# Shared expert to expert tiles: four expert weights in SyncE's queue ahead of the first turned products, no other queue beside the turns

## The chip, the core and the metric

The kernel runs on one core of a Trainium2 chip. The metric is the device time of one execution in microseconds (us). TensorE is PE here, VectorE DVE, ScalarE ACT, GpSimd POOL, SyncE SP; "SPq" and "ACTq" are the instructions with which SP and ACT issue DMAs. DMAs issued by SP run in the profile's queue q1, those of ACT in q10, those of POOL in q0.

## The reference

Two decoder layers on x (8 x 256 rows of 512). Each has an attention over a context and a feed-forward part. The change lies almost wholly in the last part, a mixture of experts with one shared expert:

```python
def _L1_ffn_ref(hidden_states, gate_w, w1, w2, sw1, sw2, sw3):
    x = hidden_states.reshape(-1, H)                      # 2048 x 512, layer-normed
    scores = softmax(x @ gate_w.T)                        # 8 experts
    topk_w, topk_idx = lax.top_k(scores, 2)
    topk_w = topk_w / (topk_w.sum(-1, keepdims=True) + 1e-20)
    cw = zeros((T, 8)).at[arange(T)[:, None], topk_idx].add(topk_w)
    for w1e, w2e, cwe in experts:                         # hidden width 352
        g, u = jnp.split(x @ w1e, 2, axis=-1)
        moe += cwe[:, None] * (silu(g) * u @ w2e)
    shared = (silu(x @ sw1.T) * (x @ sw2.T)) @ sw3.T
    return moe + shared
...
x = x + _L1_ffn_ref(_layernorm(x), ...)
```

## The kernel before, in words

All matrix products work on pairs of f16 halves (a high and a low part). The eight experts' weights are split into such halves earlier and kept in DRAM (`split_w`); the SBUF region `experts` has eight slots of 2176 KB each, and `HOME` says which expert lies in which slot. Slots 0 and 1 share their memory with `xn_all` (the rows that are scattered), others with the shared expert's weights (`sw_split`) and inputs, so an expert can be loaded only once what lay there is done with. Experts 0 and 1 are loaded early, in small parts (`load_part`).

The last third of the program has three stages.

**Routing and the scatter.** DVE works out for each row its two slots in `sorted_x`, a DRAM buffer in which the rows of one expert stand together, padded to 39 tiles of 128 rows (`SLOTS`). Each row of `xn_all` is 514 words: 512 of data, the row's number (`ID`) and its weight (`WEIGHT`). POOL scatters the 16 tiles once for each row's first expert (c = 0) and once for the second (c = 1), 32 indirect DMAs (L589). Between them DVE puts the second expert's weights into `xn_all` (`row_weights(1)`, L1586); it waits for the landing of all 16 scatters of c = 0 first.

**The shared expert.** PE runs it over four groups (m = 0 to 3) of four tiles: `shared_up(m)` (three `up_chunk`s, L863) and `shared_down(m)` (L878). ACT and DVE make the hidden products between (L1141, L1499, L1149, L1506), and DVE adds the result to `x_res` (`shared_add`, L1557, semaphore `d_acc`). On DVE the order is: products 4 and 5, then `row_weights(1)`, then `shared_add(0)`, then products 6, 7 and so on. POOL stores each group's `x_res` to the output (L599), after its last scatter.

**The tiles.** For tile i, PE runs `tile_up(i)` (L918, L919: 48 matmuls on `xgT`, the turned rows of the tile), ACT and DVE make the hidden product in two halves (`th_parts`), SP turns it by a DMA transpose into `thT` (`turn_hidden`, L482), and PE runs `tile_down(i)` (L936, 9 matmuls). PE's order is up(0), up(1), up(2), down(0), up(3), down(1), up(4) and so on: one up and one down in each step. SP also turns the rows (`turn_rows`, L476, three buffers) out of `sorted_x`. The two extra words of all rows come into `tail` with one DMA of 4992 small pieces (L485), issued ahead of the first turn. ACT scales the down product by the row's weight (L1179), and POOL adds it to the output with indirect DMAs (L614).

What sets the order is a program written out by hand for each engine, with semaphores between them; SP issues its DMAs in the order of its program, and a wait on SP holds all behind it. In front of `turn_hidden(0)`, SP has the tail, `turn_rows(0)` to `(2)`, and experts 2 and 3 (L489). ACT issues experts 4 and 5 when the shared expert's last up product is out (L1162), and experts 6 and 7 when its last sum is (`d_acc`, L1189). POOL lets PE use the pairs in order (`experts_in_order`).

At the program's start, DVE takes the statistics of the first batch of rows when POOL says that all inputs of this batch are there (`batches_loaded`, L521 and L1206).

Of the kernel before, what the change touches and what calls it, by code (L numbers as in the profile page):

```python
# [5 lines left out]
def build_decoder_pair(nc, x_in, ctx_in, ctxT_in, mask_in, ffn_in, scales_in, dscale_in, wh_in, whT_in, wg_in, wo_in,  # L6
# [5 lines left out]
    P = 128  # L12
# [29 lines left out]
    with ctx_stack as top:  # L42
# [204 lines left out]
        a_shift, a_one, mask_row_loaded = sem("a_shift"), sem("a_one"), sem("mask_row_loaded")  # L247
        a_xnT_psum, a_xnT = (sem("a_" + n, 1) for n in ("xnT_psum", "xnT"))
# [6 lines left out]
        out_stored = sem("out_stored")  # L255
# [29 lines left out]
        d_scattered = sem("d_scattered")  # L285
# [7 lines left out]
        tail_loaded = loads[5]  # L293
# [6 lines left out]
        def x_turns(i):  # L300
            return loaded_inputs(2) + 16 * (i // XR) + 16
# [7 lines left out]
        e23_loaded, e45_loaded, e67_loaded = ring_loaded  # L309
# [39 lines left out]
        def loaded_inputs(b):  # L349
            return 48 if b else 32  # L350
# [5 lines left out]
        HOME = [5, 6, 0, 1, 2, 3, 4, 7]  # L356
        RING_DONE = 16 * (FC // RAW)

        def expert_weights(e):
            return (experts[:, HOME[e], :].rearrange("p (k u) -> p k u", k=KC), split_w[e].rearrange("k p u -> p k u"))  # L360

# [4 lines left out]
        def _(sp):  # L366
# [7 lines left out]
            for b in range(BATCH):  # L374
                sp.dma_start(x_res[:, ROWT * b:ROWT * (b + 1), :], xv[b]).then_inc(loads[b], 16)
# [82 lines left out]
            def load_part(e, k, s):  # L458
                to, weights = expert_weights(e)
                sp.dma_start(to[:, k, s * UNIT:(s + 1) * UNIT], weights[:, k, s * UNIT:(s + 1) * UNIT]).then_inc(loads[e], 16)  # L460
# [33 lines left out]
            sp.wait_ge(out_stored, 16 * GROUPS * len(outs))  # L494
# [5 lines left out]
        def _(pool):  # L500
# [1202 lines left out]
```

## Time and profile before

| | us |
|---|---|
| median of 3 runs | 900.46 (899.19 to 901.45) |
| the profiled execution's own time | 901.0 |
| its span, first to last instruction | 899.2 |
| PE busy | 818.7 (91% of the span) |
| DVE, ACT, POOL busy | 465.5, 300.4, 250.5 |
| mean granted clock of TensorE, as a share of 2.4 GHz | 0.967 |

The execution of the profile takes 1.8 us more than its span, and 0.5 us more than the median. PE is the engine to read: where it is busy through a stage, the stage takes what its matmuls take; where it is idle, the row of the instruction after the gap says what it waited for. The granted clock shows whether PE, when busy, ran at 2.4 GHz (1.00) or at 1.2 GHz (0.50). In the page's 40 slices of 22.5 us, PE is busy for 30% of the one from 652 to 674 us and for 70% of the one from 584 to 607; the others below 90% are the first, the last and four with 70 or 80%.

### The profile page before, as it was taken

The page shows a single profiled execution, that of the slowest core. Times are in us where ns is not written, and L with a number is a line of the kernel's source. Part 1 is how long each engine was busy: PE and PEld are TensorE (multiplying, and loading weights), DVE is VectorE, ACT ScalarE, POOL GpSimd, SP SyncE. Part 2 cuts the span into 40 slices and gives each one's busy share as a digit, 9 for nine tenths or more (in the row PEclk, how much of TensorE's full clock was granted, in tenths as well). Part 3 has the DMA queues.
Part 4 walks back from the last instruction along what each step waited for, and adds up shares of the span by engine and source line. Part 5 has one row for each costly group of instructions (what it writes and reads, how often), then busy time and mean ns, then how long its engine had stood idle before and what let it go on. Part 6 is the DMA issues. An engine that isn't in the chain of part 4 may idle for free. (4 is left out here: it accounts for less than half of the span.)

```text
span 899.2 us, 12666 instructions
## 1 busy us (share of the span) xinstructions
PE 818.7 (91%) x4191; PEld 432.8 (48%) x4191; DVE 465.5 (52%) x843; ACT 300.4 (33%) x466; POOL 250.5 (28%) x234
## 2 busy tenths in 40 slices
PE   4997899999999999999989989979939999999993
PEld 2654444444444444865434435534524555555551
DVE  3788688487778775633379887623311221111110
ACT  2654344355455454531022223111012333222221
POOL 1100000010011000000167751365104555555564
PEclk9999899999999999999989999989967999999997
DMA  9932121669889886690248787447997899999984
GB/s 306 381 112 102 36 83 36 216 204 273 214 253 248 237 245 225 213 340 1 99 93 183 180 182 219 175 180 217 356 377 115 124 139 124 140 130 128 135 122 56
DMA packets 190090, 161.82 MB, mean 180 GB/s; under 512 B 141265, under 2 KB 155345, under 8 KB 190034
## 3 DMA queue, kind: packets, MB, share of 16 engines
q1 hardware_dynamic: 172976, 129.31, 54.8%
q0 software_dynamic: 14944, 22.85, 13.3%
q10 hardware_dynamic: 2114, 8.92, 2.6%
q8 instruction: 36, 0.59, 0.3%
q14 instruction: 20, 0.16, 0.1%
HBM read 71.11 MB, written 57.35 MB: 143 GB/s over the span
## 5 line engine op out<-in xcount | busy, mean ns | idle before, releaser
L699 PE MATMUL bank<-xT,wq 128*128 128x512 f16 (+1 forms) x768 | 175.0, 382 | 2.6 <-DVE xT L1276 2.6
L614 POOL DMA_INDIRECT out<-xn,tail x78 | 121.1, 1553 | 122.7 <-DMA out<-xn,tail 38.6
L918 PE MATMUL bank<-experts,xgT 128*128 x468 | 142.2, 317 | 2.2 <-DMA xgT<-sorted_x 2.2
L919 PE MATMUL bank<-experts,xgT 128*128 x468 | 142.2, 317 | 0.0
L699 PEld LDWEIGHTS bank<-xT,wq 128*128 128x128 f16 x768 | 75.4, 98 | 95.1 <-DVE xT L1276 3.5
L1626 DVE SCALAR_TENSOR_TENSOR th<-bank,tg 128x352 f32<-128x352 f32 x39 | 20.5, 525 | 154.3 <-ACT tg L1168 154.3
L936 PE MATMUL bank<-experts,thT 128*128 x351 | 84.1, 386 | 16.2 <-DMA thT<-th_parts 15.1
L515 POOL TENSOR_SCALAR vareps<-meanvar 128x4 f32<-128x4 f32 x8 | 1.8, 228 | 294.0 <-DVE meanvar L1260 294.0
L712 PE MATMUL bank<-wq,fT_hi 128*128 128x512 f16 x192 | 72.8, 379 | 6.9 <-DVE fT_lo L1326 3.7
L712 PE MATMUL bank<-wq,fT_lo 128*128 128x512 f16 x192 | 72.8, 379 | 0.0
L863 PE MATMUL bank<-xT,sw_split 128*128 128x512 f16 (+1 forms) x288 | 65.5, 389 | 6.1 <-DVE hp L1499 6.1
L1168 ACT ACTIVATE tg<-bank 128x352 f32<-128x352 f32 x39 | 18.1, 463 | 131.0 <-PE bank L919 128.1
L1321 DVE SCALAR_TENSOR_TENSOR fused<-bank,scales,silu 128x512 f32<-128x512 f32 x48 | 35.7, 745 | 49.9 <-issue 36.3
L918 PEld LDWEIGHTS bank<-experts,xgT 128*128 128x128 f16 x468 | 46.3, 99 | 30.3 <-issue 3.1
L936 PEld LDWEIGHTS bank<-experts,thT 128*128 128x128 f16 x351 | 34.7, 99 | 54.4 <-issue 19.4
L919 PEld LDWEIGHTS bank<-experts,xgT 128*128 128x128 f16 x468 | 46.3, 99 | 27.4
L821 PE MATMUL bank<-wgo_hi,zT 128*128 128x512 f16 x128 | 43.5, 403 | 10.0 <-DMA zT<-z_parts 9.8
L1036 ACT ACTIVATE silu<-bank,scales 128x512 f32<-128x512 f32 x48 | 32.9, 685 | 51.4 <-PE bank L699 51.1
L863 PEld LDWEIGHTS bank<-xT,sw_split 128*128 128x128 f16 (+1 forms) x288 | 31.2, 110 | 38.7 <-DVE hp L1499 6.6
L1310 DVE SCALAR_TENSOR_TENSOR unit_split<-unit_f,unit_split 128x1088 f16<-128x1088 f32 x36 | 46.2, 1284 | 5.1 <-ACT unit_split L1031 5.1
L1047 ACT ACTIVATE fT_hi<-fused 128x512 f16<-128x512 f32 x48 | 30.0, 625 | 47.8 <-DVE fused L1321 47.8
L1031 ACT ACTIVATE unit_split<-unit_f 128x1088 f16<-128x1088 f32 x36 | 39.8, 1106 | 18.4 <-DMA unit_f<-in_experts 18.3
(197 smaller groups left out, 1243.9 us busy)
## 6 DMA issues: line engine op xcount, KB each, us to landing
unit_f<-in_experts SPq DMA_DIRECT2D x36, 544.0 KB, 4.8
split_w<-unit_split SPq DMA_DIRECT2D x36, 544.0 KB, 3.7
sorted_x<-pad_row SPq DMA_DIRECT2D x3, 3341.0 KB, 25.6
raw<-in_ffn SPq DMA_DIRECT2D x12, 768.0 KB, 4.5
experts<-split_w ACTq DMA_DIRECT2D x4, 2176.0 KB, 26.1
experts<-split_w SPq DMA_DIRECT2D x16, 272.0 KB, 3.2
experts<-split_w SPq DMA_DIRECT2D x2, 2176.0 KB, 22.7
x_res<-in_x SPq DMA_DIRECT2D x8, 512.0 KB, 10.1
```

The lines of the kernel that those rows point to most:

```text
L614: pool.indirect_dma_start(o, bass.IndirectOffsetOnAxis(tail[:, i, 0:1], 0), ty[:, i % YR, half[h]], None, compute_op=ALU.add,).then_inc(t_ ...
L699: last = pe.matmul(bank[at][:], wq[:, c, (t * KC + k) * P:(t * KC + k + 1) * P], part[:, k, bass.ds(g * GW, GW)], start=(k == 0 and part i ...
L712: last = pe.matmul(bank[4 + i][:], part[:, c % FR, i * P:(i + 1) * P], wq[:, c, 2 * DIM:QW], start=(c == 0 and part is fT_hi), stop=(c == ...
L821: last = pe.matmul(bank[4 + t % 2][:], zT[:, t % 2, part * KC + k, :], w[:, 1, k, :], start=(k == 0 and n == 0), stop=(k == KC - 1 and n = ...
L863: last = pe.matmul(bank[at][0:rows, :], w1_part(w, k, t * HID + c * P, rows), part[:, k, m * GW:(m + 1) * GW], start=(k == 0 and i == 0), ...
L918: pe.matmul(bank[2 * half][:, 0:HID], rows, experts[:, home, at:at + HID], start=first, stop=end)
L919: last = pe.matmul(bank[2 * half + 1][:, 0:HID], rows, experts[:, home, at + HID:at + 2 * HID], start=first, stop=end)
L936: last = pe.matmul(bank[4][:], thT[:, half, part * 3 + c, :], block[:, :, w, 2 * HID + c * P:2 * HID + (c + 1) * P], start=(c == 0 and n = ...
L1031: act.activation(unit_split[:, slot, 0, :], unit_f32[:, slot, :], ACT.Copy, scale=WS).then_inc(u_hi, 1)
L1036: act.activation(silu[:, slot, :], bank[slot][:], ACT.Silu, scale=gscale[:, c:c + 1]).then_inc(b_silu, 1)
L1310: dve.scalar_tensor_tensor(unit_split[:, slot, 1, :], unit_f32[:, slot, :], WS, unit_split[:, slot, 0, :], ALU.mult, ALU.subtract).then_in ...
L1321: dve.scalar_tensor_tensor(fused[:, c % 2, :], bank[2 + slot][:], uscale[:, c:c + 1], silu[:, slot, :], ALU.mult, ALU.mult).then_inc(b_fus ...
```

## The change

- **Scatter.** The scatters count on two semaphores, one for tiles 0 to 7 and one for 8 to 15. The second experts' weights are written by POOL itself, eight tiles at a time, in its own program between the scatters. DVE's wait and its `row_weights(1)` are gone.
- **Tail.** `turn_rows(i)` issues the transpose and then a small DMA for this tile's two extra words, on the same semaphore (which now counts 32 per tile). The single tail DMA is gone.
- **Experts.** ACT loads experts 2 and 3 after the last up product. SP loads 4 and 5 behind `turn_rows(2)`, waits for the shared expert's last sum, and loads 6 and 7; then it goes on to `turn_hidden(0)`. `HOME` and DVE's table of slots (four operations more) follow. ACT has no load left beside the tiles.
- **Stores.** SP stores groups 0 and 1 of the output, ahead of its wait for the scatter; POOL keeps groups 2 and 3.
- **Start.** DVE's statistics of batch 0 wait for its rows alone (`first_rows_loaded`). ACT's `power_above` for weight block 7 comes after `copy_probsT(7)`.

The core of the diff:

```diff
+        SG = 8
+        scattered = [sem(f"scattered{i}") for i in range(TILES // SG)]
...
-        HOME = [5, 6, 0, 1, 2, 3, 4, 7]
+        HOME = [5, 6, 2, 3, 0, 1, 4, 7]
...
+            for m in range(GROUPS - 2):
+                sp.wait_ge(d_acc, done(d_acc, m * GT + GT - 1))
+                store_group(sp, m, out_stored)
+
             def turn_rows(i):
                 if i >= XR:
                     sp.wait_ge(t_gu, i - XR + 1)
-                sp.dma_start_transpose(xgT[:, i % XR], sorted_x[i * P:(i + 1) * P, 0:DIM].bitcast(F16)).then_inc(x_loaded[i % XR], 16)
+                rows = sorted_x[i * P:(i + 1) * P, :]
+                sp.dma_start_transpose(xgT[:, i % XR], rows[:, 0:DIM].bitcast(F16)).then_inc(x_loaded[i % XR], 16)
+                sp.dma_start(tail[:, i, :], rows[:, DIM:ROW]).then_inc(x_loaded[i % XR], 16)
...
-            sp.wait_ge(d_scattered, 16 * TOP_K * TILES)
-            sp.dma_start(tail[:], sorted_x.rearrange("(i p) w -> p i w", p=P)[:, :, DIM:ROW]).then_inc(tail_loaded, 16)
+            for i in range(TILES // SG):
+                sp.wait_ge(scattered[i], 16 * SG * TOP_K)
             for i in range(XR):
                 turn_rows(i)
-            for e in (2, 3):
-                sp.dma_start(*expert_weights(e)).then_inc(e23_loaded, 16)
+            for e in (4, 5):
+                load_expert(sp, e, 1, e45_loaded)
+            sp.wait_ge(d_acc, done(d_acc, TILES - 1))
+            for e in (6, 7):
+                load_expert(sp, e, 1, e67_loaded)
             for i in range(SLOTS):
                 turn_hidden(i)
                 if i + XR < SLOTS:
                     turn_rows(i + XR)
...
             for c in range(TOP_K):
-                pool.wait_ge(d_weighted, c + 2)
                 for t in range(TILES):
                     at = c * TILES + t
+                    if c and t % SG == 0:
+                        pool.wait_ge(scattered[t // SG], 16 * SG)
+                        pool.tensor_scalar(xn_all[:, t:t + SG, WEIGHT].bitcast(F32),
+                                           slot_f32[:, TOP_K + c, t:t + SG].unsqueeze(2), 1.0 / WS, None,
+                                           ALU.mult).then_inc(d_weighted, 1)
+                    if t % SG == 0:
+                        pool.wait_ge(d_weighted, 2 + (t // SG + 1 if c else 0))
                     pool.indirect_dma_start(
                         sorted_x, bass.IndirectOffsetOnAxis(slot_u32[:, at:at + 1], 0), xn_all[:, t, :], None,
-                    ).then_inc(d_scattered, 16)
+                    ).then_inc(scattered[t // SG], 16)
...
             act.wait_ge(d_up_ps, 3 * GROUPS)
-            for e in (4, 5):
-                act.dma_start(*expert_weights(e)).then_inc(e45_loaded, 16)
+            for e in (2, 3):
+                load_expert(act, e, 1, e23_loaded)
...
             act.wait_ge(d_acc, done(d_acc, TILES - 1))
-            for e in (6, 7):
-                act.dma_start(*expert_weights(e)).then_inc(e67_loaded, 16)
             tile_silu(0)
...
-                dve.wait_ge(batches_loaded, b + 1)
+                if b:
+                    dve.wait_ge(batches_loaded, b + 1)
+                else:
+                    dve.wait_ge(first_rows_loaded, 16)
...
-            dve.wait_ge(d_scattered, 16 * TILES)
-            row_weights(1)
             shared_add(0)
```

SP's queue from the last rows of the stage ahead to the first turned products, before (`xn_all` is loaded for the scatter, `xgT` are turned rows, `thT` turned hidden products):

```order
L456 DMA row_store<-row_parts 128x1024
L472 DMA xn_all<-row_store 128x16x1024
L485 DMA tail<-sorted_x 128x39x2
L476 DMA_TRANSPOSE xgT<-sorted_x 128x8x128 x3
L489 DMA experts<-split_w 128x4x2176 x2
L482 DMA_TRANSPOSE thT<-th_parts 128x6x128
```

The same stretch of SP's queue now:

```order
L467 DMA row_store<-row_parts 128x1024
L483 DMA xn_all<-row_store 128x16x1024
L370 DMA out<-x_res 128x4x256 x4
L492 DMA_TRANSPOSE xgT<-sorted_x 128x8x128
L493 DMA tail<-sorted_x 128x2
...
L365 DMA experts<-split_w 128x4x2176 x4
L499 DMA_TRANSPOSE thT<-th_parts 128x6x128
```

The stores of two groups stand ahead of the turned rows, each turn has a small DMA behind it, and four experts instead of two stand ahead of the first turned product.

DVE's program around the second experts' weights, before (`hp` and `hT_lo` are hidden products 4 and 5 of the shared expert, `x_res` the sum of group 0):

```order
L1499 SCALAR_TENSOR_TENSOR hp<-bank,hg 96x512
L1506 TENSOR_TENSOR hT_lo<-hp,hT_hi 96x512
L1586 TENSOR_SCALAR xn_all<-slot_f 128x16
L1557 SCALAR_TENSOR_TENSOR x_res<-bank,x_res 128x512 x4
L1499 SCALAR_TENSOR_TENSOR hp<-bank,hg 128x512
```

The same place now:

```order
L1534 TENSOR_TENSOR hT_lo<-hp,hT_hi 128x512
L1527 SCALAR_TENSOR_TENSOR hp<-bank,hg 96x512
L1534 TENSOR_TENSOR hT_lo<-hp,hT_hi 96x512
L1585 SCALAR_TENSOR_TENSOR x_res<-bank,x_res 128x512 x4
L1527 SCALAR_TENSOR_TENSOR hp<-bank,hg 128x512
```

The write into `xn_all`, with the wait ahead of it, has left DVE's program, and the sum of group 0 follows the hidden products directly.

## Rows read from the trace of the kernel before

**Rows 1.** Busy time by stage: window, PE, PEld, DVE, ACT, POOL, clock, DMA, GB/s.

```profile
640.00:660.00 20.00, 17.68 (x105) 9.95 (x102) 5.46 (x9) 2.44 (x5) 3.06 (x5) 0.99 1.03 411
660.00:680.00 20.00, 6.41 (x18) 2.61 (x19) 0.56 (x1) 1.21 (x2) 1.94 (x2) 0.50 1.06 299
720.00:760.00 40.00, 40.00 (x242) 23.46 (x241) 7.58 (x14) 11.81 (x22) 22.45 (x15) 1.00 0.96 136
```

**Rows 2.** Timeline of PE, shared expert and first tiles: start, us, instruction, idle before.

```profile
600.30 6.01 PE L863 MATMUL bank<-xT,sw_split 128*96 128x512 f16 x16 [6.07 <-DVE hp L1499]
...
657.36 0.31 PE L919 MATMUL bank<-experts,xgT 128*128 x1
671.42 4.02 PE L936 MATMUL bank<-experts,thT 128*128 x9 [13.74 <-DMA thT<-th_parts]
677.61 0.47 PE L918 MATMUL bank<-experts,xgT 128*128 x1 [2.17 <-DMA xgT<-sorted_x]
...
684.13 2.10 PE L936 MATMUL bank<-experts,thT 128*128 x9
...
689.65 2.11 PE L936 MATMUL bank<-experts,thT 128*128 x9
```

**Rows 3.** Waits between 560 and 700 us: in total, times, longest.

```profile
DVE xn_all L1586 <- DMA sorted_x<-xn_all,slot_u: 17.1, 1, 17.1
```

**Rows 4.** Short windows around PE's two gaps, for the granted clock (columns as in rows 1).

```profile
600.00:603.00 3.00, 2.70 (x7) 1.37 (x8) 1.61 (x4) 1.74 (x3) 2.32 (x3) 0.50 0.46 175
603.00:606.00 3.00, 3.00 (x11) 1.52 (x10) 0.62 (x1) 0.52 (x1) 2.39 (x3) 0.65 0.63 233
...
683.00:686.00 3.00, 3.00 (x16) 1.49 (x15) 0.58 (x2) 0.98 (x2) 0.00 (x0) 0.90 0.04 5
```

**Rows 5.** Timeline of POOL: the first and last of 16 scatters of c = 1.

```profile
597.54 0.95 POOL L589 DMA_INDIRECT sorted_x<-xn_all,slot_u  x1 [2.80 <-DVE xn_all L1586]
...
616.68 0.96 POOL L589 DMA_INDIRECT sorted_x<-xn_all,slot_u  x1 [0.30 <-issue]
```

**Rows 6.** Timeline of SP's queue: when it issues, and how long.

```profile
620.62 11.28 SPq L476 DMA_TRANSPOSE xgT<-sorted_x  x3
631.95 1.13 SPq L489 DMA_DIRECT2D experts<-split_w  x2
652.87 1.33 SPq L482 DMA_TRANSPOSE thT<-th_parts  x1
...
692.05 1.21 SPq L482 DMA_TRANSPOSE thT<-th_parts  x1
```

**Rows 7.** Timeline of ACT: its two issues of expert weights.

```profile
632.18 1.00 ACTq L1162 DMA_DIRECT2D experts<-split_w  x2
647.70 1.03 ACTq L1189 DMA_DIRECT2D experts<-split_w  x2
```

**Rows 8.** Issue to landing: expert 6, 7, first thT, a thT and xgT at 693, tail.

```profile
experts<-split_w ACTq DMA_DIRECT2D x1, 2176.0 KB, 23.4
experts<-split_w ACTq DMA_DIRECT2D x1, 2176.0 KB, 28.8
thT<-th_parts SPq DMA_TRANSPOSE x1, 18.4
thT<-th_parts SPq DMA_TRANSPOSE x1, 2.8
xgT<-sorted_x SPq DMA_TRANSPOSE x1, 4.7
tail<-sorted_x SPq DMA_DIRECT2D x1, 39.0 KB, 10.0
```

**Rows 9.** Timeline of DVE in the first batches, with the idle time before.

```profile
6.76 1.29 DVE L1206 BATCH_NORM_STATS2 stats<-x_res 128x6 f32<-128x512 f32 x2 [1.81 <-POOLq L521]
...
24.18 1.29 DVE L1206 BATCH_NORM_STATS2 stats<-x_res 128x6 f32<-128x512 f32 x2 [2.64 <-POOLq L521]
...
33.54 0.69 DVE L1219 TENSOR_REDUCE rowmax<-bank 128x2 f32<-128x512 f32 x1 [1.58 <-PE bank L646]
```

More of the change, by code:

```diff
@@ L349, in loaded_inputs, with load_expert, store_group @@
         def loaded_inputs(b):
-            return 48 if b else 32
+            return 48 if b else 16
         def inside(t):
             return not isinstance(t, int) or 0 <= t < TILES
-        HOME = [5, 6, 0, 1, 2, 3, 4, 7]
+        HOME = [5, 6, 2, 3, 0, 1, 4, 7]
         RING_DONE = 16 * (FC // RAW)
-        def expert_weights(e):
-            return (experts[:, HOME[e], :].rearrange("p (k u) -> p k u", k=KC), split_w[e].rearrange("k p u -> p k u"))
+        def load_expert(engine, e, pieces, signal):
+            to = experts[:, HOME[e], :].rearrange("p (k s u) -> p s k u", k=KC, s=pieces)
+            weights = split_w[e].rearrange("k p (s u) -> p s k u", s=pieces)
+            for s in range(pieces):
+                engine.dma_start(to[:, s], weights[:, s]).then_inc(signal, 16)
+        def store_group(engine, m, signal):
+            for h, o in enumerate(outs):
+                columns = slice(h * DIM // len(outs), (h + 1) * DIM // len(outs))
+                engine.dma_start(o[0:TOK, :].rearrange("(t p) d -> p t d", p=P)[:, m * GT:(m + 1) * GT, :],
+                                 x_res[:, m * GT:(m + 1) * GT, columns]).then_inc(signal, 16)
         block = top.enter_context(nc.Block())
@@ L374, in _ @@
             for b in range(BATCH):
-                sp.dma_start(x_res[:, ROWT * b:ROWT * (b + 1), :], xv[b]).then_inc(loads[b], 16)
+                sp.dma_start(x_res[:, ROWT * b:ROWT * (b + 1), :], xv[b]).then_inc(loads[b] if b else first_rows_loaded, 16)
                 sp.dma_start(ctxT[:, :, b * CTX:(b + 1) * CTX], tv[b]).then_inc(loads[b], 16)
@@ L458, in load_part @@
             def load_part(e, k, s):
-                to, weights = expert_weights(e)
-                sp.dma_start(to[:, k, s * UNIT:(s + 1) * UNIT], weights[:, k, s * UNIT:(s + 1) * UNIT]).then_inc(loads[e], 16)
+                part = slice((2 * k + s) * UNIT, (2 * k + s + 1) * UNIT)
+                sp.dma_start(experts[:, HOME[e], part], split_w[e, k, :, s * UNIT:(s + 1) * UNIT]).then_inc(loads[e], 16)
             parts_left = [(e, k, s) for e in range(2) for k in range(KC) for s in range(2)]
@@ L493, in _ @@
                     turn_rows(i + XR)
-            sp.wait_ge(out_stored, 16 * GROUPS * len(outs))
+            sp.wait_ge(out_stored, 16 * (GROUPS - 2) * len(outs))
+            sp.wait_ge(last_stored, 16 * 2 * len(outs))
             for h in range(len(outs)):
@@ L1014, in _ @@
                     exponentials(s + 1)
-                if 0 <= s < BATCH:
+                if 0 <= s < BATCH - 1:
                     power_above(s)
+            power_above(BATCH - 1)
             def split_hi(g, s, n=0):
@@ L1599, in _ @@
             home, need = (tile_facts[:, n] for n in range(2))
-            place(dve.tensor_scalar(late[:], tile_expert[:], 6.5, 2.0, ALU.is_gt, ALU.mult))
-            place(dve.tensor_scalar(home, tile_expert[:], 1.5, 7.0, ALU.is_lt, ALU.mult))
-            place(dve.tensor_tensor(home, home, late[:], ALU.add))
-            place(dve.scalar_tensor_tensor(home, tile_expert[:], -2.0, home, ALU.add, ALU.add))
+            place(dve.tensor_scalar(home, tile_expert[:], 1.5, 5.0, ALU.is_lt, ALU.mult))
+            place(dve.tensor_tensor(home, home, tile_expert[:], ALU.add))
+            for above_expert, step in ((3.5, -4.0), (5.5, 2.0), (6.5, 2.0)):
+                place(dve.tensor_scalar(late[:], tile_expert[:], above_expert, step, ALU.is_gt, ALU.mult))
+                place(dve.tensor_tensor(home, home, late[:], ALU.add))
             place(dve.tensor_scalar(late[:], tile_expert[:], 3.5, 1.0, ALU.is_gt, ALU.add))
```

38 lines of the change are left out of this document (17 added, 21 removed).

## The prediction

> **What bounds the kernel now.** I read the page's busy times first, then PE's windows by stage, then PE's timeline at the two places where it is idle, and from there what it waits for. In the tile loop PE is busy 40.00 of 40 us at full clock [rows 1], one step taking 689.65 - 684.13 = 5.52 us [rows 2]. So a gain must come from ahead of the loop, where PE loses time twice.
>
> The first loss is in the shared expert: PE stands for 6.07 us until 600.30 and waits for a hidden product of DVE [rows 2]. DVE is late because it waited 17.1 us for the scatter to land before it wrote `xn_all` [rows 3]. PE then runs at 1.2 GHz: the clock is 0.50 up to 603 and 0.65 in the next 3 us [rows 4], that is 2.1 us of those at half. So 2.7 + 2.1 = 4.8 us are run at half clock, and 2.4 lost.
>
> The second loss is at the first tiles. PE ends `tile_up(2)` at 657.68 and waits 13.74 us for the first `thT`; after the down product it waits 2.17 us for `xgT` of tile 3 [rows 2]. The clock is 0.50 all through 660 to 680 [rows 1] and 0.90 in 683 to 686 [rows 4], so half until 683.6. From 671.42 to 683.6 PE is busy for 12.2 - 2.2 = 10.0 us and loses 5.0. The cause is DMA: the first `thT` is issued at 652.87 [rows 6] and lands 18.4 us later, where one in the loop takes 2.8 [rows 8]. In 640 to 660 the DMA engines are full, with 411 GB/s [rows 1], by experts that SP issued at 631.95 [rows 6] and ACT at 632.18 and 647.70 [rows 7].
>
> **The change part by part.**
>
> *Scatter and weights.* DVE's wait and write go. Products 6 and 7 then follow in time, and PE goes from its up products into the next without a stop: -6.07 - 2.4 = **-8.5 us** to the end of the shared expert. What is late next there is nothing that I see, since DVE's wait was the only releaser of that gap. POOL takes over the write in two pieces; the gap of 2.80 us ahead of its 17th scatter [rows 5] shrinks to the write itself. POOL's small operations are not costed closely: the two of them have up to 2.8 us of cover in that gap. I take the scatter to end 1.5 us earlier (bounds 0 and 2.8). Four more DVE operations on the slot table, under 1 us, lie under PE's first down group and up products.
>
> *Stores of groups 0 and 1.* They go from POOL, after its last scatter at 616.68 [rows 5], to SP. SP now stands behind two sums of DVE there; the second belongs to a down group of PE that ends some 30 us before the shared expert does, and so ahead of the scatter's end. Nothing else is due on SP in that time, so I cost them at nothing; were that sum late, every turn and the loads of experts 4 and 5 would be late with it.
>
> *Tail.* Before, three turns took 11.28 us to issue behind the large tail DMA [rows 6], and SP issued experts 2 and 3 only at 631.95. Now the turns start at about 618.5, and each takes about 1.3 us of issue plus a small DMA, so SP comes to experts 4 and 5 at about 623.5. ACT comes to 2 and 3 when the last up product is out, 632.18 - 8.5 = 623.7. So the big loads start **8.4 us earlier** on both queues.
>
> *The first turned product.* It is now last in one queue behind four experts. When does it land? Lower bound: 6 x 2176 KB and the two late stores (8 tiles of 128 x 512 words, 2048 KB) are 15.47 MB, at 411 GB/s 37.6 us, from 623.5 to 661.1, and 2.8 for the turn: 663.9. Upper bound: the last expert landed at about 648.1 + 28.8 = 676.9 [rows 7, 8]; shifted by 8.4 that is 668.5, and with 2.8 for the turn 671.3. In the second number two turns are counted that ran beside ACT's last experts and now come behind. I take **667.5**, the middle. PE would be ready for it at 657.68 - 8.5 = 649.2. Its idle time is 18.3 us where it was 13.74: **+4.6 us**. So half of the 8.5 us is given back here: an earlier PE meets a load that has moved earlier by as much, but the turn must let all of it pass.
>
> The Trainium skill ("DMA: Bandwidth & Descriptors", section "Where 436 GB/s comes from") holds that transfers between DRAM and SBUF are bound at about 358 GB/s by the DRAM side. The trace does not agree, with its 411 GB/s [rows 1]. By the page's figure the loads would take 43.2 us, the turn would land 5.6 us later than I take it, and the time would be 896.6.
>
> *The second wait.* `xgT` of tile 3 follows the first `thT` in a queue with nothing beside it. At 693 such a pair lands within about 3 us of each other (issue 1.2 us apart, 2.8 and 4.7 to landing [rows 6, 8]), and the down product takes 4.02 at half clock [rows 2]. So it is there: **-2.2 us**.
>
> *The clock after the gap.* Before, PE stood once more in the low stretch. Without that I take the stretch after the first gap, 4.8 us at half [rows 4], for a loss of 2.4 instead of 5.0: **-2.6 us** (bounds 0 and -2.6, since this gap is longer than that one).
>
> *The loop.* The small DMA per tile adds one issue to SP, which issues two turns of 1.2 to 1.3 us in 5.52. The turns land 2.8 and 4.7 us after issue, about 5 us before PE needs them. Nothing on the path.
>
> *Start.* DVE's first statistics can begin up to 1.81 us earlier [rows 9]. But the fourth batch's still wait for their data until 24.18 [rows 9], so PE's early lead gets through only where DVE waits for PE, as the 1.58 us at 33.54 [rows 9]. I take **-0.8** (bounds 0 and -1.8). ACT's moved `power_above` lies beside PE's last readout, for which DVE's next split waits anyway; without that cover it would cost one pass of ACT over a block.
>
> Sum: -8.5 + 4.6 - 2.2 - 2.6 - 0.8 = **-9.5 us**. The profiled execution's 901.0 becomes 891.5 (span 889.7), and the median, 0.5 lower, **891.0**.
>
> **The rivals.**
>
> *One queue alone is slower than two (slower than before).* Place: after experts 2 and 3 are in, SP's queue moves 6 and 7 alone. If one queue had only half of 411 GB/s, their 4.46 MB would take 21.7 us instead of 10.8, and the turn would land at 678.4: +10.9, which gives 901.9, and 904.5 if the clock stays low as long as before. It decides from a landing at 677 on. Against it: experts 6 and 7 landed at 671.1 and 676.9 [rows 7, 8], 2.23 MB in 5.8 us out of ACT's queue while SP's carried only turns.
>
> *The tail comes back in the loop.* If its 10.0 us [rows 8] are paid in 39 parts on the path, 36 steps pay 0.26 us each, +9.3: 900.3. For it: the DMA share is 0.96 in the loop [rows 1]. Against: PE has no idle time there and the turns have margin.
>
> *The turn does not wait for the experts.* If DMAs in one queue were not served in order, it would be issued at 652.87 - 8.5 = 644.4 and land at 647.2, before PE is ready: -8.5 - 13.7 - 2.2 - 5.0 - 0.8 = -30.2, or 870. Against: 18.4 us for the first turn, behind experts in the same queue [rows 6, 8].
>
> *The loads run below 411 GB/s.* In 660 to 680, with turns between the experts, 299 GB/s were moved [rows 1]. At 355, the mean of the two, the 15.47 MB take 43.6 us instead of 37.6: +6.0, or 897.0, still a gain. Against it: 640 to 660 is the stretch with only experts and stores, as the new one is.
>
> **How the numbers follow.** Forecast 0.72; slower loads 0.05; early turn 0.05; tail in the loop 0.09; slow single queue 0.09. What a measurement of this kernel can tell from no change is about 0.3%, 2.7 us, so "same" is 897.8 to 903.2. Faster: 0.72 + 0.05 + 0.05 = 0.82. Same: the tail's 0.09 and 0.02 of the single queue, 0.11. Slower: the single queue's other 0.07. The range takes the bounds of the unknown terms: turn at 663.9 (-3.6) and the start's last 1.0 give 886.4; turn at 671.3 (+3.8), no clock gain (+2.6) and no start gain (+0.8) give 898.2. So 886 to 898.5.
>
> **What would show it.** Right: no gap of PE ahead of 600, and the last shared product at about 638 (less the start's gain); experts on both queues from about 623.5; one gap of about 18 us before the first down product, none before tile 3; steps of 5.52 us as before. Wrong: a first `thT` much before 664 or after 671, a step longer than 5.52, turned rows that hold up the first tile, or a new wait of POOL between the scatters that delays the turns.

## The result, and the profile after

| | before | after |
|---|---|---|
| median, us | 900.29 (20 runs, 896.11 to 909.29) | 896.07 (20 runs, 893.56 to 899.9) |
| the profiled execution's own time | 901.0 | 895.46 |
| its span | 899.2 | 893.7 |
| mean granted clock | 0.967 | 0.976 |

The ratio is 0.9961, with a 95% interval of 0.9948 to 0.9975. So the kernel is faster, by 4.2 us between the medians (3.5 by the ratio), where 9.5 were forecast. The two profiled executions differ by 5.5 us, since that of before lies 0.7 us above its median and that of after 0.6 below.

The windows of after, with the columns of [rows 1]:

```profile
580.00:600.00 20.00, 20.00 (x94) 9.26 (x93) 8.48 (x18) 3.95 (x7) 15.11 (x17) 1.00 0.73 256
...
640.00:660.00 20.00, 13.61 (x86) 8.11 (x83) 4.07 (x7) 2.43 (x5) 1.56 (x3) 0.97 1.02 416
660.00:680.00 20.00, 9.59 (x40) 4.70 (x41) 1.08 (x2) 1.80 (x4) 3.29 (x2) 0.60 0.88 236
...
720.00:760.00 40.00, 40.00 (x242) 23.48 (x241) 7.59 (x14) 11.81 (x22) 22.66 (x15) 1.00 0.89 132
```

The gap ahead of 600 is gone: PE is busy for 20.00 of 20 us there, at full clock. The loop is as before, 40.00 of 40. What is left is one gap, seen in PE's timeline (rows as in [rows 2]):

```profile
670.41 4.02 PE L961 MATMUL bank<-experts,thT 128*128 x9 [16.80 <-DMA thT<-th_parts]
...
678.62 2.11 PE L961 MATMUL bank<-experts,thT 128*128 x9
...
684.14 2.11 PE L961 MATMUL bank<-experts,thT 128*128 x9
```

No row between the first two waits for `xgT`, so the second wait of [rows 2] is gone. From the second down product to the end of the span it is 893.7 - 678.62 = 215.08 us, before 899.2 - 684.13 = 215.07. SP's queue, as in [rows 6] (in the merged rows of four stores and four experts lie waits of SP for sums of DVE, 13.0 us in that of the experts):

```profile
589.19 24.32 SPq L370 DMA_DIRECT2D out<-x_res  x4
622.55 1.25 SPq L492 DMA_TRANSPOSE xgT<-sorted_x  x1
...
629.19 15.80 SPq L365 DMA_DIRECT2D experts<-split_w  x4
648.80 14.05 SPq L499 DMA_TRANSPOSE thT<-th_parts  x1
```

All of this is shifted against the forecast. POOL's first scatter shows by how much. It began at 574.13 before; this is the first one after, with the last one as in [rows 5]:

```profile
578.71 1.26 POOL L616 DMA_INDIRECT sorted_x<-xn_all,slot_u  x1 [23.95 <-issue]
...
619.27 0.97 POOL L616 DMA_INDIRECT sorted_x<-xn_all,slot_u  x1 [0.30 <-issue]
```

4.58 us are lost before this part of the program begins, and the place is at the very start. DVE before (the row ahead of the first of [rows 9]) and ACT before:

```profile
3.73 1.22 DVE L1281 TENSOR_SCALAR maskbias<-mask_row 1x2048 bf16<-1x2048 uint8 x1 [3.73 <-DMA mask_row<-in_mask]
```

```profile
1.08 0.54 ACTq L1006 DMA_DIRECT2D mask_row<-in_mask  x1
1.72 1.28 ACT L981 ACT_TABLE_LOAD   x1 [1.72 <-POOL minus_least L502]
```

The same of after:

```profile
10.06 1.21 DVE L1309 TENSOR_SCALAR maskbias<-mask_row 1x2048 bf16<-1x2048 uint8 x1 [10.06 <-DMA mask_row<-in_mask]
11.20 1.26 DVE L1234 BATCH_NORM_STATS2 stats<-x_res 128x6 f32<-128x512 f32 x2
```

```profile
4.51 0.54 ACTq L1033 DMA_DIRECT2D mask_row<-in_mask  x1
5.14 1.28 ACT L1008 ACT_TABLE_LOAD   x1 [5.14 <-DMA x_res<-in_x]
14.24 1.52 ACT L1008 ACTIVATE xn<-x_res,shift,rstd 128x512 f32<-128x512 f32 x2 [7.81 <-DVE shift L1242]
```

The change also has a line that the list in "The change" leaves out: a wait of ACT for the first rows, ahead of ACT's DMA of the mask row. That DMA is issued at 4.51 instead of 1.08 and lands at 10.06 instead of 3.73. DVE's first instruction needs the row, so the statistics of batch 0, which were to begin earlier, begin at 11.20 instead of 6.76.

Put in the forecast's own terms, from the spans of the two profiles:

| stretch | forecast | after | worked out from |
|---|---|---|---|
| start, to the first scatter | -0.8 | +4.6 | 578.71 - 574.13 |
| from there to PE being ready for the first `thT` | -8.5 | -8.6 | (670.41 - 16.80 - 578.71) - (657.68 - 574.13) |
| the wait for it | +4.6 | +3.1 | 16.80 - 13.74 |
| first to second down product (second wait and clock) | -4.8 | -4.5 | (678.62 - 670.41) - (684.13 - 671.42) |
| from there to the end | 0 | 0.0 | 215.08 - 215.07 |
| sum | -9.5 | -5.5 | before rounding; 893.7 - 899.2 |

### The profile page after: what moved, and what is told of

It is laid out like the page before. It is cut to its first block and busy times, and to the rows that moved or that the text cites. A ratio compares the mean times of both kernels' runs of the same rounds, so it can differ in the third digit from the quotient of the medians.

```text
span 893.7 us, 12712 instructions
## 1 busy us (share of the span) xinstructions
PE 814.6 (91%) x4191; PEld 431.4 (48%) x4191; DVE 466.2 (52%) x846; ACT 300.2 (34%) x466; POOL 250.4 (28%) x232
## 5 line engine op out<-in xcount | busy, mean ns | idle before, releaser
L943 PE MATMUL bank<-experts,xgT 128*128 x468 | 140.7, 314 | 0.0
L944 PE MATMUL bank<-experts,xgT 128*128 x468 | 140.6, 314 | 0.0
L888 PE MATMUL bank<-xT,sw_split 128*128 128x512 f16 (+1 forms) x288 | 63.0, 379 | 0.0
L846 PE MATMUL bank<-wgo_hi,zT 128*128 128x512 f16 x128 | 43.0, 399 | 10.2 <-DMA zT<-z_parts 10.0
```

What stands on the lines that cost most here:

```text
L846: last = pe.matmul(bank[4 + t % 2][:], zT[:, t % 2, part * KC + k, :], w[:, 1, k, :], start=(k == 0 and n == 0), stop=(k == KC - 1 and n = ...
L888: last = pe.matmul(bank[at][0:rows, :], w1_part(w, k, t * HID + c * P, rows), part[:, k, m * GW:(m + 1) * GW], start=(k == 0 and i == 0), ...
L943: pe.matmul(bank[2 * half][:, 0:HID], rows, experts[:, home, at:at + HID], start=first, stop=end)
L944: last = pe.matmul(bank[2 * half + 1][:, 0:HID], rows, experts[:, home, at + HID:at + 2 * HID], start=first, stop=end)
```

## The experiments

The theory: the start costs 4.6 us by the mask row behind ACT's wait, and the rest came as forecast. Rivals: the start is chance, and the loss belongs to the scatter or the tiles. The kernels below ran on several chips, each beside runs of the kernel before on its own chip. The medians of before were 899.54 us (for the mask row moved, the start alone, the scatter alone, and experts 6 and 7 on ACT), 899.65 (the old start, scatter and tail, and the first two kernels that load 6 and 7 in the loop), 900.55 (scatter, tail and stores, and POOL's later wait) and 899.09 (eighths and spaced). The ratio is to those runs, with its 95% interval. Kernels of different chips are best compared by their distance from their own.

### The start

**ACT's wait behind the mask row's DMA**

```diff
-            act.wait_ge(first_rows_loaded, 16)
 ...
             act.dma_start(mask_row[:], mask_in.unsqueeze(0)).then_inc(mask_row_loaded, 16)
+            act.wait_ge(first_rows_loaded, 16)
```

> The changed kernel with one line moved: ACT's new wait for the first batch's rows stands behind its DMA of the mask row instead of ahead of it. Theory (the start): in the changed kernel ACT issues the mask row at 4.51 us instead of 1.08, it lands at 10.0 behind SP's inputs instead of 3.7, and DVE's first instruction needs it, so everything begins 4.4 us late. Then this kernel is 4.4 to 5.5 us faster than the changed one: about 891, DVE's first statistics near 5 us, PE's first matmul near 10, the first load of experts near 623.5, the first thT landing near 666. Rival (the 4.4 us come from the order of inputs or from the clock, not from this wait): no faster than the changed kernel, 896.

Measured: 892.65 us (891.43 to 893.5), ratio 0.9918 (0.9889 to 0.9946). That is 6.9 us below before, where the change is 4.2 below. The first scatter began at 574.64. By the same table its terms are +0.5, -8.6, +5.2, -5.5 and +0.2. One moved line takes the start's loss away, and the interval lies below that of the change, so the cause is shown. But the gain of up to 1.81 us that the start's edit was made for did not come. ACT at the start of this kernel:

```profile
1.08 0.54 ACTq L1031 DMA_DIRECT2D mask_row<-in_mask  x1
8.58 1.28 ACT L1006 ACT_TABLE_LOAD   x1 [8.58 <-DVE shift L1241]
9.88 1.52 ACT L1006 ACTIVATE xn<-x_res,shift,rstd 128x512 f32<-128x512 f32 x2
```

DVE's shift (an input of ACT's first activation) began 1.3 us earlier than before, at 8.35 instead of 9.62, and ACT's table load took just that: it ran at 1.72 before, ahead of the wait for the shift, and now behind it. The normalised rows begin at 9.88; before it was 9.81. ACT's program as it is built shows why. The first activation keeps one wait, and the load stands behind the others:

```
before: ACT_TABLE_LOAD [waits a_xnT_psum]           ACTIVATE xn [waits a_shift]
here:   ACT_TABLE_LOAD [waits a_xnT_psum,a_shift]   ACTIVATE xn [waits first_rows_loaded]
```

**The start's edits alone, in the kernel before**

```diff
-            return 48 if b else 32
+            return 48 if b else 16
...
+            act.wait_ge(first_rows_loaded, 16)
...
-                dve.wait_ge(batches_loaded, b + 1)
+                if b:
+                    dve.wait_ge(batches_loaded, b + 1)
+                else:
+                    dve.wait_ge(first_rows_loaded, 16)
```

(`power_above` is moved as in the change.)

> The kernel before with the start of the change alone (first_rows_loaded with ACT's wait ahead of the mask row, DVE's statistics of batch 0, power_above moved). Theory (the start): 4.4 us slower than before, about 904.7, all of the delay there by PE's first matmul (15.9 us instead of 11.4) and still there at the first scatter (578.7 instead of 574.1). Rival (the delay is absorbed before the scatter, or comes from elsewhere): 900, at most 1 us off the kernel before.

Measured: 904.11 us (901.36 to 909.87), ratio 1.0056 (1.0035 to 1.0077), 4.6 us slower than before. The mask's operation on DVE waited as in after, and the first scatter began at 577.85 instead of 574.13:

```profile
10.01 1.22 DVE L1288 TENSOR_SCALAR maskbias<-mask_row 1x2048 bf16<-1x2048 uint8 x1 [10.01 <-DMA mask_row<-in_mask]
```

So the start's edits cost this by themselves, with nothing changed near the scatter or the tiles.

**The changed kernel with the old start**

```diff
-            act.wait_ge(first_rows_loaded, 16)
...
-                if b:
-                    dve.wait_ge(batches_loaded, b + 1)
-                else:
-                    dve.wait_ge(first_rows_loaded, 16)
+                dve.wait_ge(batches_loaded, b + 1)
```

> The changed kernel with the start of the kernel before (statistics of batch 0 wait for all inputs of the batch, ACT's program as before); the part from the scatter on as changed. If the start edits cost 4.6 us and nothing else, the first scatter begins at 574.1 to 574.6 and the time is 891.5 to 892.5, as with the mask row's DMA issued ahead of the wait (892.65). If part of those 4.6 us belongs to the scatter's edit or to run-to-run differences, it stays near 896; if ACT's table load behind the new wait cost something of its own, it comes out about 1 us below 892.65.

Measured: 894.23 us (891.05 to 897.1), ratio 0.9933 (0.9907 to 0.996). That is 5.4 us below before, where 7 to 8 were expected. The profiled execution took 891.16 and its first scatter began at 575.21. But these runs spread over 6 us, and the interval overlaps that of the change. So this kernel by itself does not show that the loss is gone, and whether the table load costs something of its own is not to be read from it.

### Which part of the change near the tiles does what

**Scatter and weights alone, in the kernel before**

```diff
-            dve.wait_ge(d_scattered, 16 * TILES)
-            row_weights(1)
...
+                    if c and t % SG == 0:
+                        pool.wait_ge(scattered[t // SG], 16 * SG)
+                        pool.tensor_scalar(xn_all[:, t:t + SG, WEIGHT].bitcast(F32), ...)
```

> The kernel before with the scatter part alone: two semaphores, POOL writes the second weights, DVE's wait is gone. Tail, queues of the experts, stores and start are those of before. Theory: PE's gap of 6.07 us and its low clock are gone, the shared expert ends 8.5 us earlier, near 638.3; SP's loads of experts 2 and 3 still start near 630 behind the large tail, so the first thT lands near 665: 892 to 894. Rival (PE only waits longer for the first thT, since the loads do not move): PE's gap before the first down product grows from 13.7 to 20 us or more, and the time is 897 to 900.

Measured: 909.78 us (908.2 to 911.48), ratio 1.0111 (1.0081 to 1.0140): slower than before, which neither the theory nor the rival had expected. SP's queue, then PE:

```profile
619.28 47.95 SPq L477 DMA_TRANSPOSE xgT<-sorted_x  x3
```

```profile
659.77 0.47 PE L926 MATMUL bank<-experts,xgT 128*128 x1 [20.70 <-DMA xgT<-sorted_x]
...
670.76 0.35 PE L926 MATMUL bank<-experts,xgT 128*128 x1 [5.13 <-DMA xgT<-sorted_x]
...
684.58 3.78 PE L944 MATMUL bank<-experts,thT 128*128 x9 [4.81 <-DMA thT<-th_parts]
```

The gap in the shared expert is gone. But PE is now early, and so ACT issues its experts at 624.32 instead of 632.18, while the first turns are still out. Before, the three turns took 11.28 us to issue [rows 6]; here they take 47.95, and the first tile waits 20.70 us for its rows.

**Scatter, and the tail in one small DMA per tile**

```diff
             def turn_rows(i):
...
+                sp.dma_start(tail[:, i, :], rows[:, DIM:ROW]).then_inc(x_loaded[i % XR], 16)
...
-            sp.dma_start(tail[:], sorted_x.rearrange("(i p) w -> p i w", p=P)[:, :, DIM:ROW]).then_inc(tail_loaded, 16)
```

> The kernel before with two parts of the change: POOL writes the second weights between the scatters, and each tile's two extra words follow its turn as a small DMA. Experts 4 to 7 stay on ACT, 2 and 3 on SP behind the first turns, the stores on POOL. Against the scatter part alone (909.8). If the large tail DMA in front of the turns was what starved them beside ACT's loads: the first turns land about 4 us after their issue, the first tile starts on time, and the time is 892 to 894, no different from the whole change with its start mended (892.65). If two queues of loads beside the turns are themselves the trouble, the turns stay late and it is 898 to 905. With experts 6 and 7 on ACT again the first turned product still waits for loads, so nothing below 890.

Measured: 900.94 us (897.4 to 913.29), ratio 1.0028 (0.9998 to 1.0058). That is 8.8 us better than with the large tail, and still no gain over before. The times spread widely here, and the profiled execution took 907.99, 7 us over the median, so its rows can show more of the hold than the median has. POOL's stores, and SP's queue beside them:

```profile
615.72 3.12 POOL L607 DMA_DIRECT2D out<-x_res  x4
```

```profile
617.80 1.27 SPq L477 DMA_TRANSPOSE xgT<-sorted_x  x1
...
620.64 4.15 SPq L477 DMA_TRANSPOSE xgT<-sorted_x  x1
...
626.22 16.86 SPq L477 DMA_TRANSPOSE xgT<-sorted_x  x1
```

The stores of groups 0 and 1 are issued just ahead of the turns, and the turns are not through when ACT's experts come at 623.28.

**The same, and groups 0 and 1 stored by SP ahead of its wait for the scatter**

```diff
+            for m in range(GROUPS - 2):
+                sp.wait_ge(d_acc, done(d_acc, m * GT + GT - 1))
+                for h, o in enumerate(outs):
+                    sp.dma_start(o[0:TOK, :] ..., x_res[:, m * GT:(m + 1) * GT, columns]).then_inc(out_stored, 16)
...
-            for m in range(GROUPS):
+            for m in range(GROUPS - 2, GROUPS):
                 pool.wait_ge(d_acc, done(d_acc, m * GT + GT - 1))
```

> The kernel before with three parts of the change: POOL writes the second weights, each tile's words follow its turn, and SP stores groups 0 and 1 ahead of its wait for the scatter. Experts as before (2, 3 on SP behind the turns; 4 to 7 on ACT), start as before. Without the third part the time was 900.94: POOL's four stores of 512 KB were issued at 615.72, just ahead of the first turn at 617.80, and the third turn took 16.86 us to issue beside ACT's experts. If the stores are what holds the turns until ACT's loads come, the three turns are issued within about 7 us as in the whole change, the first tile starts on time, and the time is 891.5 to 894. If the turns are late because ACT's experts are issued at 623 to 624 in any case, it stays at 898 to 901.

Measured: 893.13 us (892.84 to 898.09), ratio 0.9925 (0.9897 to 0.9953), as low as the whole change with its start mended. The third turn is issued at 624.97 and takes 1.24 us:

```profile
620.08 1.24 SPq L484 DMA_TRANSPOSE xgT<-sorted_x  x1
...
623.05 1.24 SPq L484 DMA_TRANSPOSE xgT<-sorted_x  x1
...
624.97 1.24 SPq L484 DMA_TRANSPOSE xgT<-sorted_x  x1
```

ACT's experts come at 625.07 here, behind it. So the scatter's 8.5 us did not come with the scatter alone, nor with the tail moved too: all three together bring 7.4 us (900.55 - 893.13), the first alone costs 10.2 (909.78 - 899.54), and the first two make no difference that can be told (900.94 beside 899.65). Scatter and stores without the tail were not run. For small transfers the Trainium skill ("DMA: Bandwidth & Descriptors", section "Rules for kernel authors") advises to coalesce many into one. These runs disagree for the tail: one DMA of 39 KB ahead of the turns was slower by 8.8 us than a small one behind each turn. The large one had three turns standing behind it.

**Experts 6 and 7 back on ACT**, in the kernel with the mask row first:

```diff
-            sp.wait_ge(d_acc, done(d_acc, TILES - 1))
-            for e in (6, 7):
-                load_expert(sp, e, 1, e67_loaded)
...
             act.wait_ge(d_acc, done(d_acc, TILES - 1))
+            for e in (6, 7):
+                load_expert(act, e, 1, e67_loaded)
```

> The changed kernel with the mask row first, and experts 6 and 7 back in ACT's queue after the shared expert's last sum, so that a second queue runs beside the first turns. Theory (what counts is that the loads start 8.5 us earlier, not the queue): the pattern of the kernel before moved by 8.5 us: first thT near 663 with a wait of about 2 us for xgT of tile 3 and the clock low for some 12 us; about 891, within 1.5 us of the kernel with all four in SP's queue. Rival (a turn beside another queue is the main loss): 4 or more us slower than that kernel, 895 or above.

Measured: 892.35 us (890.05 to 895.21), against 892.65 with both on SP. The first `thT` was waited for 18.46 us (18.95 there), and there was no second wait:

```profile
668.08 3.94 PE L958 MATMUL bank<-experts,thT 128*128 x9 [18.46 <-DMA thT<-th_parts]
...
675.43 2.11 PE L958 MATMUL bank<-experts,thT 128*128 x9
```

The theory's time came, but not its pattern (a first `thT` near 663 and a second wait of 2 us). The kernel with scatter, tail and stores, with experts 4 to 7 on ACT, has the same pattern: 18.91 us, and no second wait. So the part of the change that gave it its name, no other queue beside the turns, is worth nothing that can be told here. The Trainium skill ("DMA: Bandwidth & Descriptors", section "Issuing engines are not separate DMA queues") has the transfers of all issuing engines run on the same 16 DMA engines, and the run agrees: the first turn lands when the bytes ahead of it and beside it are through.

### Experts 6 and 7 out of the first turn's way

If the bytes ahead of the first `thT` set PE's wait, it must shrink with them.

**Loads of 6 and 7 in the tile loop**, in the kernel with the mask row first:

```diff
-            for e in (6, 7):
-                load_expert(sp, e, 1, e67_loaded)
             for i in range(SLOTS):
                 turn_hidden(i)
...
+                if 1 <= i <= 2:
+                    load_expert(sp, 5 + i, 1, e67_loaded)
```

> The changed kernel, mask row ahead of ACT's wait, with experts 6 and 7 taken out from in front of the first turned product: SP loads 6 behind the second turned product and 7 behind the third, in the tile loop. This order presumes that the first four tiles need neither of them, which is so for these inputs. If the bytes of the loads ahead of the first turn set PE's gap: the four experts and the two late stores left are 11.0 MB, 26.8 us at 411 GB/s, from about 624 to 651, so the first thT lands at 651 to 654, PE's gap is 2 to 5 us instead of 18.95, and the time is 877 to 880. Rival: each of the two loads then holds a turned product in the loop for about 5.5 us, which gives 884 to 888. If the turn's lateness has another cause than the loads in front of it: 892.

Measured: 894.52 us (893.07 to 896.99), ratio 0.9934 (0.9906 to 0.9962): no better. The bytes ahead do set the wait: PE waited 7.40 us for the first `thT` instead of 18.95, though 2 to 5 were expected. The gain was lost after it.

**The same, without ACT's wait for the first rows**

```diff
             act.dma_start(mask_row[:], mask_in.unsqueeze(0)).then_inc(mask_row_loaded, 16)
-            act.wait_ge(first_rows_loaded, 16)
```

> As the run with experts 6 and 7 loaded in the loop, and ACT's wait for the first rows taken out altogether: ACT waits for DVE's shift, which is computed from these rows. The order then has ACT's table load ahead of that wait, as before the change. If the table load of 1.28 us on the path is what ate the start's gain: the first normalised rows start at about 8.6 instead of 9.88, PE's first matmul at about 10.2, and the time is 1 to 1.3 us below that run's. If the lead is lost anyway at the later batches, whose inputs come no earlier: no difference.

Measured: 892.87 us (891.65 to 896.85), ratio 0.9925 (0.9899 to 0.9951). The table load went back to 1.73 and the first normalised rows began at 7.79, but those of the second batch at 16.87, as in the kernel before (16.90): the lead ends where the second batch's inputs are waited for, and the first scatter began at 574.06 (574.13 before). In the three kernels below with this start it began at 572.85, 576.21 and 574.70, and in four with the old start between 573.89 and 575.21, so no gain of the start can be told. The profile also shows where the gain at the first `thT` went. POOL's waits from 640 us on, in total, times, longest:

```profile
POOL out L638 <- DMA out<-xn,tail: 66.2, 38, 2.8
POOL out L638 <- DMA experts<-split_w: 34.8, 1, 34.8
```

POOL waits for experts 6 and 7 in front of its first add to the output. Then each add waits for the one before to land, 38 times in a row, and POOL, not PE, ends the program: PE's last down product began at 865.41, 8.3 us earlier than in the kernel with the old start (873.72), and the span is 1.3 us longer (890.7 to 889.4).

**POOL's wait for 6 and 7 behind eight tiles**

```diff
-            for pair_loaded, value in ((e23_loaded, RING_DONE + 32), (e45_loaded, RING_DONE + 32), (e67_loaded, 32 * 1)):
+            for pair_loaded, value in ((e23_loaded, RING_DONE + 32), (e45_loaded, RING_DONE + 32)):
...
             for i in range(SLOTS):
+                if i == 8:
+                    pool.wait_ge(e67_loaded, 32 * 1)
+                    pool.sem_inc(experts_in_order, 1)
```

> As the last kernel with experts 6 and 7 loaded in the loop (892.87, first down product at 655.29), but POOL's wait for these two experts stands behind its eighth tile's adds instead of ahead of the first. The order presumes that the first tiles need neither of them, which is so for these inputs. In that run POOL's first add began at 675.34, after 34.77 us of wait for the experts, and its adds (each waits for the one before to land) ended the program, 19.5 us after PE's last matmul began. Theory: that wait hid PE's gain. Then POOL's first add begins at about 661, PE's last down product ends about 207 us after the first, near 864, the end comes 15.7 us after its start, and the time is 879 to 883. Rival: the loads of 6 and 7 fill the DMA engines until about 676, the adds land late anyway and POOL stays behind: 886 to 889. If POOL's wait had nothing to do with it: 892.9.

Measured: 888.96 us (886.26 to 890.54), ratio 0.9855 (0.9823 to 0.9886). POOL's first add began at 662.14. That is 11.6 us below before, where the last kernel was 6.8 below: a gain of 4.8 us and not the 10 to 14 of the theory, and a time within the rival's 886 to 889. PE's timeline has a part of the rest:

```profile
656.98 3.60 PE L963 MATMUL bank<-experts,thT 128*128 x9 [9.31 <-DMA thT<-th_parts]
...
670.41 2.11 PE L963 MATMUL bank<-experts,thT 128*128 x9 [0.72 <-DMA thT<-th_parts]
...
681.56 4.02 PE L963 MATMUL bank<-experts,thT 128*128 x9 [3.56 <-DMA thT<-th_parts]
```

The step before 681.56 took 11.15 us instead of 5.52. The turns come late, PE stands again, and the 4.02 us of the product show the half clock (0.83 over 680 to 700). The two loads alone do not explain it: they stand at the same place in the kernel of 892.87 us, where PE waited 0.53 us in all behind its first `thT` in this stretch (2.18 in the one of 894.52). What is new is that POOL's adds run beside them from 662.14 on. That they are the cause is not shown, as no run parts the two.

**The two loads in eighths, and spaced**

```diff
-                if 1 <= i <= 2:
-                    load_expert(sp, 5 + i, 1, e67_loaded)
+                if 1 <= i <= 16:
+                    e, s = 6 + (i - 1) // 8, (i - 1) % 8
+                    ...
+                    sp.dma_start(to[:, s], weights[:, s]).then_inc(e67_loaded, 16)
```

> As the kernel of 888.96 us, but experts 6 and 7 are loaded in eighths of 272 KB, one behind the turns of each of the steps 1 to 16, and POOL waits for them ahead of its 20th tile's adds. The order presumes that the tiles up to there need neither expert, which is so for these inputs. Theory: in that kernel the two loads of 2176 KB in following steps held turned products (4.3 us of waits behind the first) and brought a second stretch at half clock in 680 to 690. An eighth is 0.7 us at 411 GB/s, and a turn lands with some 2 to 3 us to spare. Then PE waits once, 7 to 10 us at the first down product, and the time is 881 to 884. Rival: the DMA engines, with a share of 0.86 to 0.93 in the loop, have no room for an eighth per step, each of 16 steps is 0.3 to 0.7 us longer, and it is 887 to 893.

```diff
-                if 1 <= i <= 2:
-                    load_expert(sp, 5 + i, 1, e67_loaded)
+                if i in (3, 8):
+                    load_expert(sp, 6 + i // 8, 1, e67_loaded)
```

> As the kernel of 888.96 us, but expert 6 is loaded whole behind the turns of step 3 and expert 7 behind those of step 8, and POOL waits for both ahead of its 12th tile's adds; the same holds of the inputs. If one load of 5.4 us is covered by the margin of the turns (they land about 3 us before PE needs them) and only the two in a row were too much: PE waits up to 2.5 us twice, the clock holds, and the time is 882 to 886. If a whole load always costs its 5.4 us: 888 to 889, as with the loads in a row.

Measured: eighths 883.77 us (882.35 to 890.52), ratio 0.9831 (0.9798 to 0.9864); spaced 889.62 us (888.55 to 893.49), ratio 0.9895 (0.9867 to 0.9922). PE and the windows with the eighths:

```profile
657.10 4.00 PE L966 MATMUL bank<-experts,thT 128*128 x9 [6.43 <-DMA thT<-th_parts]
...
664.51 2.11 PE L966 MATMUL bank<-experts,thT 128*128 x9
```

```profile
660.00:680.00 20.00, 20.00 (x119) 11.67 (x118) 3.25 (x6) 5.71 (x10) 9.50 (x6) 0.98 1.04 162
...
720.00:760.00 40.00, 40.00 (x239) 23.24 (x238) 8.11 (x15) 12.47 (x23) 22.27 (x15) 1.00 1.11 165
```

Behind the first `thT` PE waits only at the last two tiles (1.12 and 1.48 us; before has 1.12 and 1.37 there), and DMA takes 165 GB/s instead of 132. This version is the best here, 15.3 us below before (899.09 - 883.77), where the change is 4.2 below. It presumes that the tiles up to the wait need neither expert; for other inputs the waits would have to follow the counts of rows. With whole loads spaced out the theory missed, though PE waited less than it allowed: 1.14 us at 682.87 and 0.76 at 711.85. PE's last down product begins 5.0 us earlier than with loads in a row (867.84 instead of 872.80), but the span is only 0.7 us shorter (887.8 instead of 888.5). In both kernels POOL's adds end the program late: 884.4 - 864.62 = 19.8 us from the start of PE's last down product with the eighths and 887.8 - 867.84 = 20.0 spaced, but 15.7 with loads in a row (888.5 - 872.80) and 15.2 with the mask row first (891.0 - 875.84).

## Why the prediction was right in its direction and wrong in its size

**The step that failed** is the start: "I take **-0.8** (bounds 0 and -1.8)". It was +4.6, of the other sign and far outside the bounds. The forecast read DVE's 1.81 us of wait [rows 9] as all that the edit could touch. It did not ask what stands behind the wait that the edit gives ACT: the next instruction of ACT there is the DMA of the mask row, and DVE's row just ahead of [rows 9] waits for that row. The start's edits alone cost 904.11 - 899.54 = 4.6 us. With +4.6 in the place of -0.8, the sum is -4.1, and the medians differ by 4.2. That they come so near is partly chance: the two profiles differ by 5.5, as the wait for the first `thT` grew by 3.1 us and not by 4.6.

**A second step had the right number and the wrong reason.** *The second wait* was to go because nothing runs beside SP's queue. It went, but it is gone as well in both kernels that have experts 6 and 7 in ACT's queue (892.35 and 893.13 us). It is still there with the start's edits alone (2.22 us), so its end comes with scatter, tail and stores together; which part of these does it stays open.

Point by point:

- *Scatter and weights*, -8.5: -8.6. POOL's two small writes opened no new wait on PE's path, and the scatter took 2.0 us less from its first to its last DMA (40.56 instead of 42.55), where 1.5 was taken.
- *Tail* and *stores*: the sum had them right, at nothing on the path, but not their part. "I cost them at nothing" holds for the change; without the move of the stores it is 900.94 instead of 893.13. Their worth is that turns are through before ACT's loads, which have moved earlier, begin.
- *The first turned product*: the experts' loads began at 628.12 (ACT) and 629.19 (SP), that is 623.5 and 624.6 without the start's 4.6, where 623.5 was forecast. The landing was forecast at 667.5 less the start's 0.8, that is 666.7; it was 670.41, or 665.8 without the start's 4.6. Inside the bounds of 663.9 and 671.3. But that it is last in one queue is not what sets it, as the wait was as long with experts 6 and 7 on ACT.
- *The second wait* and *the clock*, -2.2 and -2.6: -4.5 together. The granted clock is 0.71 over 670 to 680.
- *The loop*, 0: 0.0. The steps are 5.52 us with a small DMA in each.
- *The rivals*: the slow single queue, the late tail and the early turn did not come. The loads ran at 416 GB/s in 640 to 660, where [rows 1] have 411, so the rival of slow loads fell for that stretch (over 660 to 670, with turns among the last loads, it was 350). The 358 GB/s of the Trainium skill ("DMA: Bandwidth & Descriptors", section "Where 436 GB/s comes from") are passed over 640 to 660, as they were before.
- Direction and range held, the range by luck: it held only because it reached up to 898.5 for a late turn and a clock that stays low, neither of which came; for the start it had no room above -0.8 + 0.8.

With the start mended the gain was 6.9 us (899.54 - 892.65) and not 9.5: 1.3 us are the start's -0.8 and +0.5; the other 1.3 are as much as the difference of profiled executions and that of medians lie apart for the change itself (5.5 and 4.2), and no run tells more of them.

## What to carry to other kernels

A wait added to an engine's program holds everything behind it on that engine, DMA issues included: list these first, and who waits for each. When an edit lets one engine run ahead, look at which transfers its lead starts earlier, and move out of their way what must be through before; here one edit alone cost 10 us and with two more brought 7. A load that is not yet needed goes behind the transfers that are waited for, in pieces that fit the slack of each step, and every wait for it, on engines off the path too, goes with it.

## What the runs showed that was not expected

- ACT's automatic table load (1.28 us) stood behind all waits of the first activation but one in the kernels before and after and with the mask row moved, so a second wait in front of that activation put it on the path (8.58 instead of 1.72). The Trainium skill ("ScalarE: Activation LUTs", section "What ACT_TABLE_LOAD costs") has 1283 ns for the load itself, and the trace agrees; the drain of some 1.4 us that it adds is not seen in this row, where the activation begins at 9.88, 1.30 us after the load.
- A small DMA issued 3.4 us later (4.51 instead of 1.08) landed 6.3 us later (10.06 instead of 3.73), beside the inputs' loads.
- A turn can take long to issue while large transfers are under way, in another queue or in its own: 16.86 us beside ACT's loads and POOL's stores (scatter and tail), 14.05 behind SP's own experts (after, 648.80), and 1.24 where it was issued ahead of ACT's loads and with no store beside it.
- In a loop with a DMA share of 0.89, sixteen loads of 272 KB cost PE nothing, and the share rose to 1.11: PE took 207.52 us from its first to its last down product (864.62 - 657.10), and 207.65 in the change, with no load there (878.06 - 670.41). With the same bytes in two loads of 2176 KB it took 210.1 to 215.8 in four kernels; a part of that are waits at the last tiles.
